# AdaLN block with a scanned attention and experts: small tensor work moved to GpSimd, router bias in a matmul, finer pad copies, new orders

## The edit

GpSimd takes over the signs and floors of the two gates (with ScalarE giving the absolute value), the folding of the first gate into the output weights and the residual, and the last two operations of chunks 0 to 2. The router bias is added by a matmul with one row into the same PSUM tile, and the router reads its logits there. The pad copies are cut from two parts of each chunk to four, with the even and odd heads as separate calls. Maxima of blocks 2 to 7 and inverses of blocks 4 to 7 lie in PSUM. The accumulator has two buffers. The orders of all four engines are changed.

```diff
+LATE_MAX, LATE_SUM = 2, 4
-PADS = ((1, 4), (4, 8))
+PADS = ((1, 3), (3, 5), (5, 7), (7, 8))
...
+        def maxima(b):
+            return (nmax if b < LATE_MAX else ps[:, 2 * BANK:3 * BANK])[:, block(b)]
+        def inverses(b):
+            return (rz if b < LATE_SUM else ps[:, 3 * BANK:4 * BANK])[:, block(b)]
...
         # GpSimd
+            def gate_signs():
+                pool.wait_ge(mod_ok, 2)
+                ab = mod[:, 2:6:3, :]
+                nc.gpsimd.tensor_scalar(ab, ab, 0.0, 2.0, ALU.is_ge, ALU.mult).then_inc(sign_step, 1)
+                pool.wait_ge(sign_step, 1)
+                nc.gpsimd.tensor_scalar(ab, ab, -1.0, None, ALU.add).then_inc(sign_step, 1)
+                pool.wait_ge(abs_ok, 1)
+                nc.gpsimd.tensor_scalar(g_abs[:, :, :], g_abs[:, :, :], FLOOR, None, ALU.max).then_inc(sign_step, 1)
+                pool.wait_ge(sign_step, 3)
+                nc.gpsimd.tensor_tensor(ab, ab, g_abs[:, :, :], ALU.mult).then_inc(sign_step, 1)
+            def fold_gate():
+                nc.gpsimd.tensor_tensor(wog[:, :], wo[:, :], mod[:, 2, :], ALU.mult).then_inc(fold, 1)
...
+                nc.gpsimd.tensor_tensor(hm[:, :, :], hh[:, :, :], mod[:, 2, :].unsqueeze(1).broadcast_to([P, NCH, D]), ALU.mult).then_inc(fold, 1)
+            def fold_input():
...
+                nc.gpsimd.tensor_tensor(hh[:, :, :], hm[:, :, :], x_sb[:, :, :], ALU.add).then_inc(fold, 1)
+            def finish(m):
...
+                nc.gpsimd.tensor_tensor(gy[:, :], yacc[:, m % 2, :], mod[:, 5, :], ALU.mult).then_inc(gy_ok, 1)
...
+                nc.gpsimd.tensor_tensor(res[:, m, :], gy[:, :], xn[:, m, :], ALU.add).then_inc(res_ok, 1)
...
+            gate_signs()
             inputs_u(0)
+            fold_gate()
             inputs_u(1)
-            inputs_u(2)
+            fold_input()
             add_inputs(0, 0)
             add_inputs(0, 1)
+            inputs_u(2)
...
             clamp_up(1, 3)
+            finish(0)
...
         # ScalarE
-                nc.scalar.activation(pad[:, g % 2, lo - 1:hi - 1, :, 0:M], source, ACT.Copy, scale=even).then_inc(pad_ok, 1)
-                nc.scalar.activation(pad[:, g % 2, lo - 1:hi - 1, :, M:PAD], source, ACT.Copy, scale=odd).then_inc(pad_ok, 1)
+                nc.scalar.activation(pad[:, g % 2, lo - 1:hi - 1, :, heads * M:(heads + 1) * M], source, ACT.Copy,
+                                     scale=odd if heads else even).then_inc(pad_ok, 1)
...
             step_out(11, 0)
-            pads(2, 0)
+            pads(2, 0, 0)
             step_out(11, 1)
-            pads(2, 1)
+            pads(2, 0, 1)
             step_out(12, 0)
+            pads(2, 1, 0)
+            pads(2, 1, 1)
             step_out(12, 1)
-            pads(3, 0)
+            pads(2, 2, 0)
             step_out(13, 0)
+            pads(2, 2, 1)
...
         # VectorE: gate_signs, fold_gate and fold_input are taken out
-                nc.vector.tensor_tensor(rl[:, :], misc(0)[:, 0:E], rb[:, :], ALU.add).then_inc(rank, 1)
+                nc.vector.max(top[:, :], misc(0)[:, 0:E]).then_inc(rank, 1)
...
             row_sum(0)
-            gate_signs()
+            row_inverse(0)
+            normalise(0)
             row_sum(1)
-            row_inverse(0)
             row_inverse(1)
-            normalise(0)
+            normalise(1)
             row_max(2)
             row_max(3)
             sub_max(2)
             sub_max(3)
-            normalise(1)
+            turn(0)
             row_sum(2)
             row_sum(3)
             row_inverse(2)
-            turn(0)
             row_inverse(3)
+            turn(1)
             normalise(2)
-            turn(1)
             normalise(3)
             row_max(4)
             row_max(5)
-            turn(2)
-            row_max(6)
             sub_max(4)
             sub_max(5)
+            turn(2)
             turn(3)
+            row_max(6)
+            row_max(7)
+            sub_max(6)
+            sub_max(7)
+            turn(4)
             row_sum(4)
...
         # TensorE
+                nc.tensor.matmul(misc(0)[:, 0:E], one_row[:, :], rb[:, :], start=True, stop=False)
+                nc.tensor.matmul(misc(0)[:, 0:E], h2t[:, m % 2, :], rw[:, :], start=False, stop=True).then_inc(r_ps, 1)
```

More of the change, by code:

```diff
@@ L629, in _ @@
             gate_exp(0)
+            modulation_out()
             logits_out("group", 0)
-            modulation_out()
+            logits_out("group", 1)
             first_v_out()
@@ L634, in _ @@
             gate_up_bias()
-            logits_out("group", 1)
             logits_out("group", 2)
+            columns_out()
             logits_out("group", 3)
+            begin(0, 0)
             logits_out("group", 4)
             logits_out("pair", 0)
+            pads(0, 0, 0)
             logits_out("pair", 1)
-            begin(0, 0)
+            pads(0, 0, 1)
             logits_out("pair", 2)
+            begin(0, 1)
+            pads(0, 1, 0)
             logits_out("pair", 3)
@@ L647, in _ @@
             gate_exp(3)
[L648 to L651, removed]
             logits_out("pair", 6)
+            logits_out("pair", 7)
+            pads(0, 1, 1)
+            logits_out("pair", 8)
+            pads(0, 2, 0)
+            pads(0, 2, 1)
             step_out(0, 0)
-            logits_out("pair", 7)
             step_out(0, 1)
-            logits_out("pair", 8)
-            pads(1, 0)
+            pads(0, 3, 0)
+            pads(0, 3, 1)
             step_out(1, 0)
-            pads(1, 1)
+            pads(1, 0, 0)
+            pads(1, 0, 1)
             step_out(1, 1)
+            pads(1, 1, 0)
+            pads(1, 1, 1)
             step_out(2, 0)
+            pads(1, 2, 0)
+            pads(1, 2, 1)
+            gate_exp(4)
+            gate_exp(5)
             step_out(2, 1)
-            gate_exp(4)
             step_out(3, 0)
-            gate_exp(5)
+            pads(1, 3, 0)
+            pads(1, 3, 1)
             step_out(3, 1)
             step_out(4, 0)
+            gate_exp(6)
             step_out(4, 1)
-            gate_exp(6)
+            gate_exp(7)
             step_out(5, 0)
@@ L685, in _ @@
             step_out(11, 0)
-            pads(2, 0)
+            pads(2, 0, 0)
             step_out(11, 1)
-            pads(2, 1)
+            pads(2, 0, 1)
             step_out(12, 0)
+            pads(2, 1, 0)
+            pads(2, 1, 1)
             step_out(12, 1)
-            pads(3, 0)
+            pads(2, 2, 0)
             step_out(13, 0)
+            pads(2, 2, 1)
+            begin(2, 0)
             step_out(13, 1)
-            begin(2, 0)
+            pads(2, 3, 0)
             begin(2, 1)
-            pads(3, 1)
+            pads(2, 3, 1)
             step_out(14, 0)
+            pads(3, 0, 0)
+            pads(3, 0, 1)
+            pick(0)
             step_out(14, 1)
-            pick(0)
+            pads(3, 1, 0)
             step_out(15, 0)
+            pads(3, 1, 1)
+            pads(3, 2, 0)
             step_out(15, 1)
+            pads(3, 2, 1)
             step_out(16, 0)
+            pads(3, 3, 0)
+            pads(3, 3, 1)
             step_out(16, 1)
@@ L849, in row_max @@
                 dve.wait_ge(lg_ok, GROUPS_OUT if BLOCKS[b][0] < 4 else len(LOGIT_JOBS))
-                nc.vector.tensor_reduce(nmax[:, block(b)], logits_of(b), AX_X, ALU.max).then_inc(nmax_ok, 1)
+                nc.vector.tensor_reduce(maxima(b), logits_of(b), AX_X, ALU.max).then_inc(nmax_ok, 1)
             def sub_max(b):
@@ L854, in sub_max @@
                 nc.vector.tensor_tensor(gates[:, block(b), :], logits_of(b),
-                                        nmax[:, block(b)].unsqueeze(2).broadcast_to([P, tokens_in(b), M1]), ALU.subtract
+                                        maxima(b).unsqueeze(2).broadcast_to([P, tokens_in(b), M1]), ALU.subtract
                                         ).then_inc(sub_ok, 1)
@@ L928, in fill_states @@
                                         AX_X, ALU.add).then_inc(y_ok, 1)
[L930 to L936, removed]
-            def fold_input():
-                dve.wait_ge(fold, 2)
-                nc.vector.tensor_tensor(hh[:, :, :], hm[:, :, :], x_sb[:, :, :], ALU.add).then_inc(fold, 1)
             def second_stats(m):
@@ L1073, in _ @@
             row_max(5)
-            turn(2)
-            row_max(6)
             sub_max(4)
             sub_max(5)
+            turn(2)
             turn(3)
+            row_max(6)
[3 more added lines that the diff above has]
+            turn(4)
             row_sum(4)
+            turn(5)
             row_sum(5)
-            turn(4)
-            sub_max(6)
-            row_max(7)
-            row_inverse(4)
-            row_sum(6)
-            turn(5)
-            sub_max(7)
-            row_inverse(5)
-            scan_sum(0)
-            fold_gate()
-            turn(6)
-            row_sum(7)
-            fold_input()
-            scan_turn(0)
+            scan_sum(0)
+            row_sum(6)
+            scan_turn(0)
```

(212 more changed lines are left out.)

211 lines of the change are left out of this document (83 added, 128 removed).

## The computation

```python
D, M, H, T, E, I = 128, 16, 8, 512, 8, 256
mod = (silu(c) @ wmod).reshape(8, 6, 1, D)            # sa, ca, ga, sb, cb, gb
ga = (2 * (ga >= 0) - 1) * maximum(abs(ga), 0.25)     # the same for gb
h = layernorm(x) * (1 + ca) + sa
# attention block, input h
n = rmsnorm(h) * norm_w
v = (n @ W_v.T).reshape(B, T, H, M)
gates = softmax((n @ W_a.T).reshape(B, T, H, M, M + 1), -1)
A, u = gates[..., 1:], gates[..., 0] * v
state[t] = A[t] @ state[t - 1] + u[t]                 # per head, 512 steps
x = x + ga * (h + state.reshape(B, T, D) @ W_out.T)
# experts, input h2 = layernorm(x) * (1 + cb) + sb
logits = h2 @ router_weight.T + router_bias           # 8 experts, the softmax of the top 4 weighs
gate, up = split(h2 @ gate_up_proj[e] + bias)
act = (clip(up, -7, 7) + 1) * min(gate, 7) * sigmoid(1.702 * min(gate, 7))
x = x + gb * sum_e combine[:, e] * (act @ down_proj[e] + down_bias[e])
```

## Where the time went without the edit

| | value |
|---|---|
| time, median of 3 (lowest, highest) | 173.69 us (173.44, 173.79) |
| the profiled execution | 173.63 us, span 171.6 us |
| span of the 8 cores | 170.2 to 171.6 us |
| VectorE (DVE) busy | 143.5 us, 84% |
| TensorE (PE) busy | 133.7 us, 78% |
| ScalarE (ACT) busy | 101.0 us, 59% |
| GpSimd (POOL) busy | 49.3 us, 29% |
| first turn starts; last step's product ends | 35.45 us; about 104 us |
| VectorE, TensorE busy in 130 to 140 us | 9.70, 9.75 us |
| gated sum and last sum of one chunk, on VectorE | 0.29 and 0.29 us |
| addition of the router bias, of one chunk | 0.16 us |

### One profiled run, no edit

The page is one execution under the profiler, slowest core; times in us unless marked ns, Lnnn a source line. Parts: engine busy times, 40 slices in busy tenths (PEclk is TensorE's granted clock), DMA queues, the critical chain, the costliest instruction groups (busy, mean ns, idle before and its releaser), DMA issues. The chain is left out here.

```text
span 171.6 us, 9643 instructions; the slowest of 8 cores (170.2 to 171.6 us)
## 1 busy us (share of the span) xinstructions
PE 133.7 (78%) x4134; PEld 122.2 (71%) x4134; DVE 143.5 (84%) x429; ACT 101.0 (59%) x287; POOL 49.3 (29%) x123
## 2 busy tenths in 40 slices
PE   0785699645669977668989995889898997898982
PEld 0564488545659877568989994879887996888972
DVE  1455999999999998879997989869999999987364
ACT  3253396998655725993325333298676675765960
POOL 1232001105122155303321221443361553335220
PEclk9999999975555555555555555599999999999999
DMA  4950000001116775544211111000000000000000
GB/s 57 227 181 0 0 0 4 2 0 40 38 38 177 216 195 149 152 136 124 74 65 67 65 67 65 0 0 6 0 0 0 19 2 2 15 0 19 0 0 15
DMA packets 8384, 9.50 MB, mean 55 GB/s; under 512 B 1576, under 2 KB 6320, under 8 KB 8368
## 3 DMA queue, kind: packets, MB, share of 16 engines
q1 hardware_dynamic: 7936, 9.24, 19.0%
q10 hardware_dynamic: 432, 0.07, 0.2%
HBM read 5.14 MB, written 0.26 MB: 32 GB/s over the span
## 5 line engine op out<-in xcount | busy, mean ns | idle before, releaser
L1368 PE MATMUL ps<-left_factors,turned 32*32 32x17 f32 x3584 | 54.2, 211 | 15.3 <-PEq L1364 14.1
L1368 PEld LDWEIGHTS ps<-left_factors,turned 32*32 32x32 f32 x3584 | 52.1, 150 | 17.5 <-issue 17.3
L1410 PE MATMUL ps<-h2t,gu_sb 128*128 128x128 f32 x256 | 34.3, 286 | 0.5 <-ACT sg L597 0.4
L1410 PEld LDWEIGHTS ps<-h2t,gu_sb 128*128 128x128 f32 x256 | 31.8, 200 | 1.3 <-ACT sg L597 0.9
L361 POOL TENSOR_TENSOR left_factors<-left_factors,u_sb 128x8 f32<-128x8 f32 x48 | 16.0, 339 | 45.7 <-ACT left_factors L549 45.7
L549 ACT ACTIVATE left_factors<-ps 128x136 f32<-128x136 f32 x48 | 13.2, 282 | 25.6 <-PE ps L1368 25.6
L593 ACT ACTIVATE up<-ps,bgu 128x128 f32<-128x128 f32 x64 | 20.2, 371 | 12.2 <-PE ps L1410 7.5
L1422 PE MATMUL ps<-dn_sb,hid 128*128 128x128 f32 x128 | 19.4, 285 | 2.3 <-DVE yacc L1013 1.3
L374 POOL TENSOR_SCALAR up<-up 128x256 f32<-128x256 f32 x32 | 15.0, 468 | 21.5 <-ACT up L593 20.5
L597 ACT ACTIVATE sg<-ps,bgu 128x128 f32<-128x128 f32 x64 | 20.4, 382 | 0.0
L879 DVE STREAM_TRANSPOSE turned<-pad 128x1024 f32<-128x1024 f32 (+1 forms) x16 | 17.5, 1097 | 2.6 <-PE ps L1368 1.4
(11 more groups left out here) (107 smaller groups left out, 173.9 us busy)
## 6 DMA issues: line engine op xcount, KB each, us to landing
path<-left_factors SPq DMA_DIRECT2D x28, 136.0 KB, 2.1
gu_sb<-gu SPq DMA_DIRECT2D x8, 256.0 KB, 3.8
wl_sb<-wl SPq DMA_DIRECT2D x3, 384.0 KB, 7.8
dn_sb<-dn SPq DMA_DIRECT2D x4, 256.0 KB
sg<-wmod SPq DMA_DIRECT2D x1, 256.0 KB, 8.5
out<-res SPq DMA_DIRECT2D x4, 64.0 KB, 1.6
x_sb<-x SPq DMA_DIRECT2D x1, 192.0 KB, 5.2
sg<-wmod SPq DMA_DIRECT2D x1, 128.0 KB, 4.0
```

Source lines behind the costliest of these rows:

```text
L1368: last = nc.tensor.matmul(step_bank(half)[rows, c, :], turned[rows, slot, half * RUNS + c, :], left[rows, slot, half, c, :], start=True, s ...
L1410: last = nc.tensor.matmul(bank[:, q * P:(q + 1) * P], gu[:, e, q * P:(q + 1) * P], h2t[:, m % 2, :], start=True, stop=True)
```

## On the chip

The kernel now needs 2.6% less time.

The changed kernel takes 169.16 us (median of 6; before 173.7 us, also 6), a ratio of 0.9741 with a 95% interval of 0.973 to 0.9753: 4.5 us faster. One of each six executions fell in a slower state of the chip and is left out of the ratio. The profiled execution took 168.95 us, span 167.1 us on core 3.

A forecast was written before the change was run, and what follows sets the result against it. VectorE was taken as the first limit, TensorE as setting the pace from 80 to 104 us. Gains of 2.5 + 1.5 + 0.7 = 4.7 us, less 0.5, gave about 4.2 us: 169.5 us, range 166.5 to 172.8 us.

The forecast's parts named there:

- I expect nothing from where maxima lie: Softmax maxima of the gates: where they are stored was expected to bring no gain, 0 us.
- VectorE freed of 3.0 us of signs and folds ahead of the turns: Before the step phase's end: gate signs and folds leave VectorE, 3.0 us less 0.5 us new idle time, gain 2.5 us.
- The long pad copies: ScalarE, steps 11 to 15: finer pad copies between the half steps should give back about 1.5 us.
- The last stage: VectorE and TensorE nearly full; VectorE loses 2.4 us, counted as 0.7 us since TensorE would soon be the limit.
- The 0.5 us taken off for slower GpSimd operations and more crossings: Deduction from the 4.7 us sum for work slower on GpSimd and more crossings between engines: 0.5 us.
- The way to the other side: Third turn starts near 46 us, steps wait, moved work only adds waits: about 175 us; chance of slower 0.13.

## Afterwards

### Why the prediction was right in its time and wrong in its parts

The forecast was 169.5 us, from 166.5 to 172.8 us; 169.16 us was measured. That the total came out is in part luck: a term that was set to nothing stood in for one that was too large.

**Main cause, as measured.** The 4.5 us are 3.3 us in steps 9 to 16 (19.3 to 16.0 us, medians over the cores), 0.6 us in steps 16 to 27, 1.3 us in the last stage, less 0.5 us lost ahead of step 9 (4.7 us by these medians of parts). In steps 9 to 16 two things went. First, GpSimd no longer waits for VectorE. Before, its adds of 8 elements were held until VectorE's product of two SBUF tiles, the gates times the inverses of their sums, ended (1.35 us for two instead of 0.22 us each), and TensorE stood still for 0.87 and 0.60 us. Putting the maxima and inverses into PSUM alone took 1.2 us off the kernel before, all of it in this stretch; putting them back into SBUF in the changed kernel cost 1.6 us. Second, ScalarE's pad copies no longer hold the step copies. With finer pads on top of PSUM the kernel before took 171.6 us, 0.9 us less again, and the stretch fell from 18.1 to 16.5 us. The last 0.5 us of the stretch came with the moved work and the new orders. With coarse pads put back, the changed kernel took 173.7 us, all that it had gained.

**"I expect nothing from where maxima lie": wrong, and the main step that failed.** This term was put at nothing and was worth 1.2 us alone and 1.6 us in the changed kernel. VectorE's product took 1.24 to 1.29 us either way; the effect was on GpSimd, whose rows the forecast did not use. The Trainium skill's page "SBUF — State Buffer", section "Who interferes with whom", says that a VectorE instruction with two SBUF inputs contends with a GpSimd instruction that reads SBUF. The trace of before shows it: each held add ended 0.1 us after the product.

**VectorE freed of 3.0 us of signs and folds ahead of the turns, counted as 2.5 us: the path was wrong.** With the signs and folds put back on VectorE the kernel took 170.2 us, 0.6 us more by the ratios and 1.0 by the medians. The forecast held that each of them moved the later turns and that the steps waited for the turns. But in the kernel before, all turns except the first were done 1.5 to 6.4 us before a product needed them. The early part of the relief bought nothing either. The first turn came 1.9 us earlier than before, yet the first product of step 0 began at the same time (36.0 and 36.2 us, medians over the cores), and its last copy came 1.1 us later. The four sign operations on GpSimd, 4.6 us instead of 1.4 (about 1.2 of it waiting for a VectorE product), answer for 0.4 us of that, by the run with signs and folds put back; ScalarE copied the step out behind logit and pad copies. What the relief did buy is later: with the folds back on VectorE, the product of block 4 came 1.2 us later (63.15 us instead of 61.95). GpSimd needs its result to prepare inputs, in its order ahead of an add for which TensorE waits, and steps 9 to 16 took 17.2 us instead of 16.0. Steps 16 to 27 took 22.4 us instead of 21.9.

**The long pad copies, counted as 1.5 us: right in mechanism, and the size fits within limits.** The stretch of steps 9 to 16 fell by 1.6 us with finer pads in the otherwise old order, of which 0.9 us reached the end. In the new order, putting the long copies back cost 4.4 us: about half in the same stretch, and half early, since the exponentials of blocks 2 and 3 then stand behind the long pads of chunk 0 and VectorE waits for them (1.43 and 0.86 us).

**The last stage, counted as 0.7 us: too small.** It became 1.3 us shorter. Putting the last two operations of chunks 0 to 2 back on VectorE gave back 0.6 us of that in the traces and 0.4 us in the time, which is not clear of the spread. The rest lies in the router and the orders, which were not tried apart.

**The 0.5 us taken off for slower GpSimd operations and more crossings** has no measurement of its own. The changed kernel was 0.5 us behind at step 9, but ScalarE's order has a part in that.

**The way to the other side,** the third turn behind two subtractions, happened in its date and not in its effect. The turn started at 46.74 us instead of 42.85, but it was done at 48.0 us and step 4, the first to need it, began at 50.65 us. Step 2, which does not use it, was 1.9 us later than before, since its second copy stood behind two pad copies and two exponentials on ScalarE (45.19 to 48.46 us). Step 3 was only 0.4 us later than before, and step 9 0.5 us, although the fifth and the seventh turn too came later (by 2.6 and 1.1 us): they were still done before they were needed.

### What to carry to other kernels

Look at the waits of the engine in the middle of a chain before counting what the busiest engine loses. Here tiny adds on GpSimd, held by a VectorE operation with two SBUF inputs, were worth 1.2 to 1.6 us, and 3 us of VectorE work moved away 0.6 to 1.0 us. Before work is counted as moved off a path, check that something waits for what follows it: VectorE was almost never idle ahead of step 9, and yet its turns were ready 1.5 us and more before they were needed. Putting one of the two inputs in PSUM, where a bank is free, removed the adds' wait and left VectorE's product at 1.29 us against 1.24 to 1.29. Long copies on the engine that also hands over a recurrence's steps should be cut to fit between the steps. Parts of such a change lean on each other: undone one by one (PSUM, fine pads, signs and folds, last sums) they cost 1.6, 4.4, 0.6 and 0.4 us, 7.0 us together, and all brought 4.5.

### What the runs showed of the hardware

- The waiting between VectorE and GpSimd goes both ways. In the changed kernel GpSimd's operation on 128x256 elements began at 25.84 us and took 0.73 us. VectorE's product, with its inverse in SBUF, began at 26.03 us, and it took 1.68 us instead of 1.29. The next GpSimd operation began at 26.52 us and took 1.27 us, where 0.22 us is usual:

```profile
22.92 1.29 DVE L932 TENSOR_TENSOR gates<-gates,rz 128x1088 f32<-128x1088 f32 x1
...
26.03 1.68 DVE L932 TENSOR_TENSOR gates<-gates,rz 128x1088 f32<-128x1088 f32 x1
```

- The same work costs GpSimd more by very different factors: the fold of 128x512 elements took 1.27 us there and 0.70 us on VectorE; a product of 128x128 took 0.45 to 0.52 us against 0.29 us; the two-operation sign step of 128x256 elements took 1.10 us against 0.29 us.
- TensorE's granted clock was at half (1.2 of 2.4 GHz) for 3.4 us, between about 21 and 26 us, on five of the eight cores of the changed kernel's profiled execution, in the middle of the logit matmuls. TensorE had been idle for 1.8 us just ahead of them (20.0 to 21.8 us on core 3, whose clock fell at 23.0 us), and it had been so too on core 2, whose clock stayed at full. In the kernel before, the clock first fell at 35 to 38 us, about the start of the steps. From GpSimd's first sign operation, ahead of the dip, to step 0's second copy it was 18.24 us on core 3, with the dip, and 18.26 us on core 4, without, so no cost of it shows.
